# Stage 1 of a gated cross-attention network, unrolled: one LayerNorm for two, input prepared in eight steps, fp8 rounding on pairs of units

### Which function is being tuned?

```python
def _layernorm(x, axis=-1, eps=1e-05):          # no weights
    m = jnp.mean(x, axis=axis, keepdims=True); v = jnp.var(x, axis=axis, keepdims=True)
    return (x - m) / jnp.sqrt(v + eps)
...
x = x + tanh(g_xattn[0]) * L0_xattn(_layernorm(x), ctx)      # stage 1
x = x + tanh(g_ffn[0])   * L0_ffn(_layernorm(x))             # mixture, 8 experts, top 2, all computed
x = x + tanh(g_xattn[1]) * L1_xattn(_layernorm(x), ctx, ctx)
x = x + tanh(g_ffn[1])   * L1_ffn(_layernorm(x))             # 8 experts, top 1, capacity 160

def L0_xattn(hidden_states, cond, ...):          # 16 query heads in 8 groups, head size 128
    def _div_clamp_fp8(x, scale):
        y = jnp.clip(x / scale, -448, 448).astype(bfloat16).astype(float32)
        return y.astype(float8_e4m3fn).astype(float32)
    def _fp8_linear_pertensor(x, wq, w_scale, in_scale):
        return einsum('bsi,oi->bso', _div_clamp_fp8(x, in_scale) * in_scale, wq) * w_scale
    ln_out = _ln(hidden_states, ln_w, ln_b)      # a second LayerNorm, eps 1e-5
    q, k, v, qx = fp8 linears of ln_out, each with its own in_scale; LayerNorm per head on q, k, qx
    core = attention(q, k, v)
    kx (LayerNorm per head), vx = cond @ w_kv_x
    xout = attention(qx, kx, vx)
    catq = _div_clamp_fp8(concatenate([core, xout]), proj_smooth)
    return (catq @ wproj) * (proj_in_scale * proj_w_scale)
```

### What was edited?

Stage 1 is written out in full for all batches. One LayerNorm with the constants (1+eps) and eps squared takes the place of two, and comes ahead of the weight splits at the start. XQ is double; the copy of the context into CT is gone and the projection reads CTXT. The preparation is split into more, smaller pieces in other steps. The rounding of the output works on two units (1024 columns) at a time, in place in CAT, which has three places; the output projection follows for both units together, at steps n-9 and n-10. The weights are loaded without a staging buffer over the place of WL, with no waits between the loads, and the splits are done up to two steps ahead. Each engine's step then only lists which parts run, as before. The core of the diff:

```diff
-CONSTS = (-0.5, EPS, 0.5, 1.0 / DH, 0.25, 0.5, 1.0 / DM, 0.25)
+CONSTS = (-0.5, EPS, 0.5, 1.0 / DH, 0.25, 0.5, 1.0 / DM, 0.25,
+          0.5, (1.0 + EPS) / DM, 0.25 * (1.0 + EPS), EPS * EPS)
...
+        wraw = place("wraw", [P, G, KD, 768], F32, at=region1 + 4 * G * KD * 768)
...
-        XQ = place("XQ", [P, 4, KD, P], F32R)
-        CT = place("CT", [P, KD, P], F32)
+        XQ = place("XQ", [P, 2, 4, KD, P], F32R)
...
-        n12 = place("n12", [P, 2, DM], F32)
+        n2 = place("n2", [P, DM], F32)
...
-        cy = place("cy", [P, 2, 512], BF16)
-        cm = place("cm", [P, 512], BF16)
-        CAT = place("CAT", [P, 2, 4, P], BF16)
+        CAT = place("CAT", [P, 3, 2, 4, P], BF16)
+        cm = place("cm", [P, 1024], BF16)
...
-        def schedule(eng, step):
-            for g in range(G):
-                step(0, g, 0)
-            with eng.Fori(1, NB - 1) as b:
-                for g in range(G):
-                    step(b, g, 1)
-            for g in range(G):
-                step(NB - 1, g, 2)
-            for g in range(LAG_F):
-                step(NB, g, 3)
...
+        def schedule(step):
+            for n in range(UNITS + LAG_F):
+                step(n, lambda lag, n=n: n - lag if 0 <= n - lag < UNITS else None)
+        def pair_end(u):
+            return u if u is not None and u % 2 else None
+        FIRST_PREP = ("stats", 0), ("norm", 1), ("T", 2), ("scale0", 3), ("scale1", 3), ("clip", 4), ("and", 4), \
+            ("magic", 5), ("add", 5), ("finish0", 6), ("finish1", 7)
+        NEXT_PREP = ("stats", -4), ("norm", -3), ("T", -1), ("scale0", 0), ("scale1", 1), ("clip", 2), ("and", 3), \
+            ("magic", 4), ("add", 5), ("finish0", 6), ("finish1", 7)
+        def prep_at(n, name):
+            for c in range(1, NB):
+                if n == G * (c - 1) + dict(FIRST_PREP if c == 1 else NEXT_PREP)[name]:
+                    return c
+            return None
+        SPLIT_AT = {0: 2, 1: 3, 2: 4, 3: 5, 4: 6, 5: 7}
+        TOKENS_AT = UNITS + 1
...
-            n = 0
             for g in range(G):
-                for k in range(KD):
-                    if n >= 3:
-                        sp.wait_ge(wh_done, n - 2)
-                        sp.wait_ge(wl_done, n - 2)
-                    sp.dma_start(stage[:, n % 3, 0:768], wqkv_in[:, g, k, :]).then_inc(stage_in[n % 3], 16)
-                    n += 1
+                if g == 0:
+                    for k in range(KD):
+                        sp.dma_start(wraw[:, g, k], wqkv_in[:, g, k, :]).then_inc(wraw_in[k], 16)
+                else:
+                    sp.dma_start(wraw[:, g], wqkv_in[:, g]).then_inc(wx_in[g], 16)
                 sp.dma_start(WX[:, g], wkvx_in[:, g]).then_inc(wx_in[g], 16)
-                if g == 0:
+                if g == 1:
...
-            for n in range(KD):
-                split_high(n)
+            split_high(0)
             act.wait_ge(first_T_done, 1)
             prep_lnT(0)
+            split_high(1)
             act.wait_ge(qaff_done, 1)
             act.wait_ge(rsm_done, 1)
...
-                if hd:
-                    normalise_last(hd[0], hd[1])
...
-                dve.wait_ge(x_in_s[0 if isinstance(c, int) and c == 0 else 1], 16)
-                nc.vector.bn_stats(lst[:, 0], X[:, c, :]).then_inc(ln_stats, 1)
-            def prep_norm1(c):
-                dve.wait_ge(ln_rstd, 2 * c + 1)
-                nc.vector.tensor_scalar(n12[:, 0], X[:, c, :], lsm[:, 0, MEAN:MEAN + 1], lsm[:, 0, RSTD:RSTD + 1], ALU.subtract, ALU.mult)\
-                    .then_inc(n1_done, 1)
-                dve.wait_ge(n1_done, c + 1)
-                nc.vector.bn_stats(lst[:, 1], n12[:, 0]).then_inc(ln_stats, 1)
-            def prep_norm2(c):
-                dve.wait_ge(ln_rstd, 2 * c + 2)
-                nc.vector.tensor_scalar(n12[:, 1], n12[:, 0], lsm[:, 1, MEAN:MEAN + 1], lsm[:, 1, RSTD:RSTD + 1], ALU.subtract, ALU.mult)\
-                    .then_inc(n2_done, 1)
+                dve.wait_ge(x_in_s[min(c, 1)], 16)
+                nc.vector.bn_stats(lst[:, :], X[:, c, :]).then_inc(ln_stats, 1)
+            def prep_norm(c):
+                dve.wait_ge(ln_rstd, c + 1)
+                wait(dve, lnT_done, c)
+                nc.vector.tensor_scalar(n2[:, :], X[:, c, :], lsm[:, MEAN:MEAN + 1], lsm[:, RSTD:RSTD + 1],
+                                        ALU.subtract, ALU.mult).then_inc(n2_done, 1)
                 dve.wait_ge(m_done, n)
                 nc.vector.tensor_tensor(y, y, m, ALU.add).then_inc(done, 1)
-            def prep_scale(c):
+            def prep_scale(c, h):
                 dve.wait_ge(lnT_done, c + 1)
                 dve.wait_ge(rsc_done, 1)
-                nc.vector.tensor_tensor(qy[:, :].rearrange("p (t k s) -> p t k s", t=4, k=KD),
-                                        lnT[:, :, :].unsqueeze(1).broadcast_to([P, 4, KD, P]),
-                                        rsc[:, :].rearrange("p (t k) -> p t k", t=4).unsqueeze(3)
-                                        .broadcast_to([P, 4, KD, P]), ALU.mult).then_inc(qi_y, 1)
-            def prep_round(c):
-                dve.wait_ge(qi_y, c + 1)
+                nc.vector.tensor_tensor(qy[:, 512 * h:512 * h + 512].rearrange("p (t k s) -> p t k s", t=2, k=KD),
+                                        lnT[:, :, :].unsqueeze(1).broadcast_to([P, 2, KD, P]),
+                                        rsc[:, 4 * h:4 * h + 4].rearrange("p (t k) -> p t k", t=2).unsqueeze(3)
+                                        .broadcast_to([P, 2, KD, P]), ALU.mult).then_inc(qi_y, 1)
+            def prep_clip(c):
+                dve.wait_ge(qi_y, 2 * c + 2)
                 clip(qy[:, :], qi_clip)
-                exponent(qy[:, :], qm[:, :], qi_clip, qi_and, c + 1)
-                magic(qm[:, :], qi_and, qi_m, c + 1)
-                add_magic(qy[:, :], qm[:, :], qi_m, qi_t, c + 1)
-            def prep_finish(c):
-                wait(dve, P_done, G * c)
+            def prep_finish(c, h):
+                wait(dve, P_done, G * (c - 1))
                 dve.wait_ge(qi_t, c + 1)
-                nc.vector.tensor_tensor(XQ[:, :, :, :].rearrange("p t k s -> p (t k s)"), qy[:, :], qm[:, :],
-                                        ALU.subtract)
-                dve.wait_ge(ctx_in_s[0 if isinstance(c, int) and c == 0 else 1], 16)
-                nc.vector.tensor_copy(CT[:, :, :], CTXT[:, c]).then_inc(xq_done, 1)
+                cols = slice(512 * h, 512 * h + 512)
+                last = nc.vector.tensor_tensor(XQ[:, c % 2, 2 * h:2 * h + 2].rearrange("p t k s -> p (t k s)"),
+                                               qy[:, cols], qm[:, cols], ALU.subtract)
+                if h == 1:
...
-            def out_finish(u, g):
-                wait(dve, F_done, u - 1)
-                dve.wait_ge(co_t, u + 1)
-                nc.vector.tensor_tensor(CAT[:, g % 2].rearrange("p j s -> p (j s)"), cy[:, g % 2], cm[:, :],
-                                        ALU.subtract).then_inc(cat_done, 1)
+            def out_round(q):
+                y = CAT[:, q % 3].rearrange("p h j s -> p (h j s)")
+                dve.wait_ge(co_y, 2 * q + 2)
+                clip(y, co_clip)
+                exponent(y, cm[:, :], co_clip, co_and, q + 1)
+                magic(cm[:, :], co_and, co_m, q + 1)
+            def out_finish(q):
+                y = CAT[:, q % 3].rearrange("p h j s -> p (h j s)")
+                add_magic(y, cm[:, :], co_m, co_t, q + 1)
+                dve.wait_ge(co_t, q + 1)
+                nc.vector.tensor_tensor(y, y, cm[:, :], ALU.subtract).then_inc(cat_done, 1)
...
+            prep_norm(0)
             split_low(0)
-            prep_norm1(0)
+            prep_scale(0, 0)
+            prep_scale(0, 1)
+            prep_clip(0)
+            exponent(qy[:, :], qm[:, :], qi_clip, qi_and, 1)
+            magic(qm[:, :], qi_and, qi_m, 1)
+            add_magic(qy[:, :], qm[:, :], qi_m, qi_t, 1)
+            prep_finish(0, 0)
+            prep_finish(0, 1)
             split_low(1)
-            prep_norm2(0)
-            prep_scale(0)
-            prep_round(0)
-            prep_finish(0)
...
+            def step(n, live):
+                hd, mx = live(LAG_NORM), live(LAG_EXP)
+                if hd is not None:
+                    head_stats(hd, hd % G)
+                if mx is not None:
+                    maxima(mx, mx % G)
+                u = pair_end(live(LAG_ROUND))
+                if u is not None:
+                    out_round(u // 2)
+                prepare(n)
+                u = pair_end(live(LAG_ADD))
+                if u is not None:
+                    out_finish(u // 2)
+                if n in SPLIT_AT:
                     for k in range(KD):
-                        split_low((g + 1) * KD + k)
-                if co:
-                    add_magic(y, cm[:, :], co_m, co_t, n)
-                if mx:
-                    dve.wait_ge(exp_done, mx[0] + 1)
```

(165 more changed lines are left out.)

120 lines of the change are left out of this document (44 added, 76 removed).

### Where does the old version spend its time?

The page is one execution under the profiler, slowest core; times in us unless marked ns, Lnnn a source line. Parts: engine busy times, 40 slices in busy tenths (PEclk is TensorE's granted clock), DMA queues, the critical chain, the costliest instruction groups (busy, mean ns, idle before and its releaser), DMA issues.

```text
span 752.0 us, 14820 instructions
## 1 busy us (share of the span) xinstructions
PE 637.4 (85%) x4350; PEld 571.0 (76%) x4350; DVE 530.4 (71%) x1667; ACT 496.4 (66%) x1560; POOL 305.4 (41%) x826
## 2 busy tenths in 40 slices
PE   0678999999999999999999966799999874299990
PEld 0677898998988988989989955577777673299990
DVE  4799999999999999999998896664464674000012
ACT  4599998998999998989989977332222561122220
POOL 2654754755646547547535530840010143300004
PEclk9979999999999999999999989699999997599995
DMA  8661000000000000000003120740000650430004
GB/s 276 168 197 37 1 3 0 0 0 0 0 0 0 0 0 0 0 0 0 0 2 113 44 93 8 304 167 0 1 1 1 238 210 1 126 121 18 20 17 120
DMA packets 16265, 42.99 MB, mean 57 GB/s; under 512 B 2128, under 2 KB 9424, under 8 KB 13792
## 3 DMA queue, kind: packets, MB, share of 16 engines
q1 hardware_dynamic: 14880, 38.29, 14.6%
q0 software_dynamic: 1344, 4.20, 2.5%
HBM read 39.86 MB, written 4.72 MB: 59 GB/s over the span
## 4 chain that ended last, share of the span: by engine, by line
DVE 30%; PE 29%; ACT 20%; POOL 9%; issue 8%; DMA 3%; DVEq 0%; POOLq 0%; SPq 0%; ACTq 0%
PE PS L1277 7%; DVE st L818 7%; DVE nrm L825 6%; ACT prob L519 6%; PE PS L1416 5%; PE PS L1295 5%; PE PS L1427 5%; POOL sm L422 3%; ACT cy L559 3%; DVE nmax L812 2%; ACT KT L535 2%; ACT raw L512 2%; ACT QT L527 2%; DMA stage<-wqkv 1%; PE PS L1286 1%
## 5 line engine op out<-in xcount | busy, mean ns | idle before, releaser
L1159 PE MATMUL PS<-WL,XQ 128*128 128x256 f32 (+1 forms) x512 | 129.6, 294 | 16.9 <-DVE CT L797 10.7
L408 POOL TENSOR_TENSOR sm<-st 128x6 f32<-128x6 f32 (+3 forms) x76 | 17.9, 235 | 288.5 <-DVE st L818 147.2
L1159 PE MATMUL PS<-WH,XQ 128*128 128x256 f32 (+1 forms) x512 | 123.3, 283 | 0.0
L1159 PEld LDWEIGHTS PS<-WL,XQ 128*128 128x128 f32 x512 | 99.9, 195 | 20.9 <-DVE CT L797 13.0
L519 ACT ACTIVATE prob<-PS,nmax 128x128 f32<-128x128 f32 x256 | 92.1, 392 | 23.9 <-DVE nmax L812 23.7
L422 POOL TENSOR_TENSOR sm<-sm,consts 128x6 f32<-128x6 f32 (+3 forms) x76 | 99.6, 1310 | 5.9
L1159 PEld LDWEIGHTS PS<-WH,XQ 128*128 128x128 f32 x512 | 100.4, 196 | 0.0
L825 DVE TENSOR_SCALAR nrm<-raw,sm 128x128 f32<-128x128 f32 x320 | 87.9, 341 | 6.9 <-POOL sm L422 5.4
L1187 PE MATMUL PS<-KT,QT 128*128 128x128 f32 x512 | 71.0, 282 | 14.9 <-ACT prob L519 13.7
L818 DVE BATCH_NORM_STATS2 st<-raw 128x6 f32<-128x128 f32 x384 | 79.9, 275 | 3.3 <-ACT V L513 3.3
L559 ACT ACTIVATE cy<-PS,rsm 128x128 bf16<-128x128 f32 x256 | 78.5, 462 | 4.5 <-PE PS L1201 4.5
(11 more groups left out here) (195 smaller groups left out, 1573.9 us busy)
## 6 DMA issues: line engine op xcount, KB each, us to landing
WI<-wiwo SPq DMA_DIRECT2D x8, 1024.0 KB, 8.3
WO<-wiwo SPq DMA_DIRECT2D x8, 1024.0 KB, 10.8
stage<-wqkv SPq DMA_DIRECT2D x16, 384.0 KB, 4.6
W<-w SPq DMA_DIRECT2D x3, 1408.0 KB, 7.3
WX<-wkvx SPq DMA_DIRECT2D x8, 256.0 KB, 4.3
WP<-wproj POOLq DMA_DIRECT2D x4, 512.0 KB, 7.4
ein<-zeros SPq DMA_DIRECT2D x16, 80.0 KB, 1.8
eout<-EO SPq DMA_DIRECT2D x8, 160.0 KB, 2.0
```

The costliest lines, as they stand in the source:

```text
L1159: mm(pP[:, bank, a:a + w1 - w0], XQ[:, t, k], W[:, g, k, w0:w1], start=(k == 0 and W is WL), stop=(k == KD - 1 and W is WH))
```

### What were the times without the change?

| what | before |
|---|---|
| median of 3 runs (lowest to highest) | 753.59 us (753.47 to 754.3) |
| profiled execution: span on the chip | 752.0 us |
| instructions in the span | 14820 |
| busy: PE / DVE / ACT / POOL | 637.4 / 530.4 / 496.4 / 305.4 us |
| stretch 100 to 160 us, busy of 60: PE / DVE / ACT / POOL | 57.91 / 57.36 / 56.75 / 33.89 us |
| stretch 40 to 60 us, busy of 20: PE / DVE / ACT / POOL | 16.10 / 19.13 / 19.02 / 11.51 us |
| stretch 40 to 60 us: granted TensorE clock, DMA share | 0.80, 0.63 |
| stretch 100 to 340 us: granted TensorE clock, DMA share | 1.00, 0.00 |
| start of L794 (which closes the input of a batch) in batch 1 | 74.31 us |
| DVE per unit, 512 columns: clip, and, magic, add, subtract | 0.280, 0.313, 0.315, 0.417, 0.415 us |
| DVE per batch, 1024 columns: clip, and, magic, add | 0.414, 0.427, 0.427, 0.692 us |
| DVE per batch: statistics L749, normalisation L753, copy L797 | 0.426, 0.400, 0.287 us |
| splits in batch 0, one group: ACT L503 x8, DVE L803 x8 | 2.86, 2.71 us |
| ACT L550, the evacuation for the next batch's input, x2 | 0.86 us |
| stretch 148 to 308 us: ACT idle until nmax from DVE | 9.8 us |

### What did the forecast say?

With VectorE relieved, ScalarE and TensorE were taken to bound the kernel. From 753.6 us, less 18 (later batches), 3.4 (start) and 4 (batch 0), plus 1.5 (drain), came 729.7; predicted 730 us, range 720 to 744.

### Did it help?

The kernel now needs 9.9% more time.

| | before | changed |
|---|---|---|
| median (lowest to highest), 4 runs each | 753.94 us (753.47 to 755.66) | 829.51 us (827.28 to 831.38) |
| span of the profiled execution | 752.0 us | 827.2 us |
| ratio, with its 95% interval | 1 | 1.0985 [1.0957, 1.1013] |

A forecast was written before the change was run, and what follows sets the result against it.

The forecast's parts named there:

- VectorE gets slack; ScalarE and TensorE then bound: Later batches: VectorE sheds 1.1 us plus about 3.3 us of rounding per batch, leaving ScalarE and TensorE as the limit.
- the 18 us: Seven later batches: saving expected from recovering 2.6 us of each batch's 3.5 us above the floor.
- The floor of 6.0 us a unit: Later units: least time for TensorE and ScalarE, from steps of 6.2 and 6.67 us; almost unchanged by the change.
- Costing the pairs by VectorE's time alone: Output rounding: one operation on 1024 columns is shorter than two on 512, saving VectorE about 3.3 us per batch.
- The hoped-for relief of VectorE: Later batches: less and more spread VectorE work stops holding back the projection and the maxima; 2.6 us a batch.
- Batch 0, forecast at 4 us less: Batch 0 (56.1 us): the 5.59 us wait for a staged weight goes, the splits of some 20 us each stay.
- The start, forecast at 3.4 us less for one LayerNorm: Start of the kernel: one LayerNorm, from 9.33 to 12.69 us, leaves the chain, saving 3.4 us.
- The drain, forecast at 1.5 us more: Drain: the output comes a step later, costing about 1.5 us.
- The strongest way to a slower time: Weights loaded as whole groups reach ScalarE late; six 5.59 us waits add 33 us, giving 763; slower had chance 0.06.
- the excess: Later batches: 3.5 us of each 51.7 us batch above the 48.2 us floor, blamed on VectorE's long steps.

### Why was the prediction wrong?

The prediction was 730 us, faster; the kernel took 829.5 us. The main cause of the slower time is a ring inside each unit's step: VectorE's statistics (1.2 us), GpSimd's eight operations on them, VectorE's normalisation (1.3 us). The rounding of the output on pairs of units puts longer VectorE operations beside GpSimd's short ones and stretches them from 3.14 to 4.48 us in sum, so a unit takes 7.34 instead of 6.42 us: 50.8 us over 55 units. With only the rounding put back to one unit at a time in its old places the kernel took 777.3 us. The second cause is the place of ScalarE's weight splits behind a wait for GpSimd, 26.8 us in batch 0; with them alone moved back to the head of the step the kernel took 804.4 us. With both it took 751.7 us.

The ring can be added up from the timelines. Means of the 52 steps from unit 10 to unit 61, in us (over the 55 units from 8 to 63, the figures used elsewhere, a unit comes out at up to 0.03 us less):

| kernel | statistics to GpSimd's first operation | GpSimd, first start to last end | to the normalisation | to the next statistics | step |
|---|---|---|---|---|---|
| before | 1.35 | 3.28 | 0.31 | 1.49 | 6.43 |
| changed | 1.42 | 4.50 | 0.11 | 1.34 | 7.36 |
| rounding put back to one unit | 1.42 | 3.61 | 0.11 | 1.34 | 6.48 |
| rounding left out | 1.42 | 3.30 | 0.13 | 1.34 | 6.18 |
| pairs, each operation cut into halves | 1.42 | 4.13 | 0.11 | 1.34 | 7.00 |
| pairs, addition and subtraction later | 1.42 | 3.78 | 0.51 | 1.33 | 7.04 |

Between the changed kernel and the rows below it GpSimd's share makes the difference, and in the last row also VectorE's own operations ahead of the normalisation. In the changed kernel the normalisation began 0.11 us after GpSimd's last operation in all 52 steps.

- "VectorE gets slack; ScalarE and TensorE then bound": this step failed, and with it the 18 us. VectorE did get slack (busy 124.45 us of 160 against 152.49), but what binds is no engine's work. It is the ring, and it was there before: in 41 of the 52 steps of the kernel before, the normalisation began 0.11 to 0.13 us after GpSimd's last operation. The list of waits hid it (0.9 us in 160 for GpSimd), because VectorE's own work ended at nearly the same time. The floor of 6.0 us a unit was read off ScalarE and TensorE; the parts of the ring of before add up to 1.2 + 3.1 + 1.3 = 5.6 us, and with some 0.4 us between the parts, an estimate from the changed kernel's 7.36 less 1.2, 4.5 and 1.3, to the same 6.0. So 6.0 could be reached only if GpSimd's part did not grow, and it grew.
- Costing the pairs by VectorE's time alone: two operations on 512 columns do take longer than one on 1024, but GpSimd's time depends on them. With the pairs kept and each operation cut into halves, so that VectorE's rounding took about as long as before, a unit still took 6.97 us; with whole operations but the addition and subtraction moved later, 7.02. So the length accounts for some 0.36 us of the 0.92 and the place for some 0.32, each changed alone; how the rest divides is not shown. With the rounding left out altogether VectorE was busy for 121.58 us of 160, and the unit took 6.18 us with TensorE busy for 157.57. Even there the ring bound in 47 of 52 steps.
- The hoped-for relief of VectorE brought nothing even without the pairs: with the splits and the rounding both put back a unit took 6.47 us, not less than the 6.42 of before, and VectorE waited 12.1 us of 160 for GpSimd. The eight GpSimd means were 3.53 us against 3.14 before. Why they stayed longer than before was not taken apart.
- Batch 0, forecast at 4 us less: the sign was wrong. I counted the splits' durations and did not look at where they stand in ScalarE's program. They moved behind the sixth head's normalisation, and VectorE's half of the split stands ahead of its own normalisation, so the steps with splits ran end to end, at 9 to 14 us each. Moving the splits took back 26.3 us of batch 0 (81.5 to 55.2). The granted clock was lower too, 0.78, 0.76 and 0.61 in the three stretches from 20 to 80 us, where before it was 0.95, 0.80 and 1.00. In the first two stretches that is not what cost the time: with the operations in halves they had 1.00 and 0.83, and batch 0 still took 82.1 us.
- The start, forecast at 3.4 us less for one LayerNorm, gave 3.9, but other things changed there as well: the first input was closed 5.7 us earlier (12.5 against 18.2). How much of this is the LayerNorm's was not taken apart.
- The drain, forecast at 1.5 us more, gave 1.5, partly by luck. This stretch holds the three later layers too, and with the rounding alone put back it took 317.2 us, 3.4 less than in the changed kernel and 1.9 less than before.
- The strongest way to a slower time (weights late as whole groups) did not happen. The DMA share was 0.16 from 40 to 60 us while ScalarE waited for GpSimd, and batch 0 came back to 55.2 us with the loads unchanged.
- One sum is off without consequence: eight units at the floor of 6.0 us are 48.0 us a batch, not 48.2, so the excess would have been 3.7 us and not 3.5.

### What carries over to other kernels?

Before giving an engine slack, look for rings that cross engines inside one step and add up their latency; it is a floor that no busy share shows. A list of waits can hide it too, where two paths end at nearly the same time: compare the end of the one engine's last operation with the start of what needs it, step by step. Price a longer VectorE operation also by what GpSimd does beside it: one fusion that saved VectorE time cost 0.9 us a unit. And when a piece of filler work is moved in an in-order program, ask which wait it now stands behind, and who waits for the piece.

### What did the runs show of the hardware?

- A GpSimd operation on 6 columns took 0.19 to 0.21 us alone and up to 1.42 us beside VectorE. The multiplication that starts together with a row of two-input VectorE operations ended 0.07 us after the last of them, at VectorE's pause for its own result. That was read off the ends in three kernels (1.35, 1.42 and 0.75 us against VectorE rows of 1.28, 1.35 and 0.68 us).
- VectorE operations with one input, on 16 bits, held it too: a clip of 1024 columns (0.41 us) made the same multiplication take 0.48 us, and the clip as two halves of 512 columns back to back 0.55 us.
- GpSimd is not held through every row of operations. Between the halves of the operation behind the clip, with one input, a GpSimd operation passed in 0.22 us; and with the rounding on one unit another, which came 0.09 us after the first of two back-to-back operations with two inputs, ended 0.05 us behind that first one (0.64 us).
- Writing stage 1 out in full costs no more than the rest of the change saves: with the splits and the rounding put back the kernel, written out, took 751.7 us against 756.4 on the same chip.
